# Last stage of a two-layer scan kernel: four skip sums of a group on VectorE, then its four gated products

## What was changed

The loop over the four blocks is split in two: first the four skip sums, then the four gated products. A wait for the gated products of the group before is added ahead of the first sum, except in the very first group. Operations, operands and buffers stay as they are.

```diff
                 def gated(g):
                     it, u = l * G + g, g % 2
                     v.wait_ge(po_in[u], (l * (G // 2) + g // 2) * 32 + 32)
+                    if it:
+                        v.wait_ge(yg_r, it * DC)
                     for m in range(DC):
                         v.wait_ge(po_mm, it * DC + m + 1)
                         v.scalar_tensor_tensor(out=yf[:, m, :], in0=xnp[:, u, m, :], scalar=Dsk[:, m, :], in1=PS[:, m, :],
                                                op0=ALU.mult, op1=ALU.add).then_inc(yf_r, 1)
+                    for m in range(DC):
                         v.wait_ge(yf_r, it * DC + m + 1 + DC)
                         v.tensor_tensor(yg[:, u, m, :], yf[:, m, :], sgp[:, u, m, :], ALU.mult).then_inc(yg_r, 1)
```

## The computation

```python
y = ys.transpose(1, 0, 2) + D * xn          # skip sum
return y * jax.nn.silu(gate) @ W_out.T      # gated product, projection
...
x = x + _L2_cond_ref(x, ...)
x = x + _L3_cond_ref(x, ...)
```

## Baseline

| | |
|---|---|
| median of 3 runs | 1807.28 us |
| profiled execution, its own time / span | 1808.23 / 1806.4 us |
| granted TensorE clock, mean of the span | 0.984 |
| PE, DVE, ACT, POOL busy | 93%, 90%, 72%, 38% |
| last stage of layer 2, 1727.0 to 1806.4: PE busy / DVE busy | 71.9 / 53.1 of 79.4 us |
| DMA share in 1742 to 1763, 1763 to 1782, 1782 to 1793 | 1.04, 0.97, 1.00 |
| skip sum, 128x512, 64 times | median 740 ns |
| gated product, 128x512, 64 times | median 691 ns |

### Its profile

How to read it: one execution, slowest core, us unless ns; L and a number is a source line. 1 busy time by engine, 2 the same in 40 slices (tenths; PEclk the granted TensorE clock), 3 DMA queues, 4 the chain that set the end, 5 groups by cost and what they waited for, 6 DMA issues and landing times.

```text
span 1806.4 us, 43811 instructions
## 1 busy us (share of the span) xinstructions
PE 1680.4 (93%) x14852; PEld 752.3 (42%) x14852; DVE 1628.6 (90%) x2492; ACT 1306.7 (72%) x2213; POOL 686.4 (38%) x702
## 2 busy tenths in 40 slices
PE   6999999999999999889999999999998899999998
PEld 3555555555554455332222224544453322222244
DVE  5899999999987999989999998779999899999976
ACT  5655555565546988889999992069898899999910
POOL 0223232232332232457666650012234576765500
PEclk9999999999999999899999999999998999999999
DMA  4000000000002444554555667624345545456677
GB/s 160 2 2 0 1 2 31 2 1 0 2 1 83 147 149 154 179 171 136 182 155 189 217 187 226 204 84 171 129 164 185 166 134 184 150 189 198 189 232 267
DMA packets 126312, 226.85 MB, mean 126 GB/s; under 512 B 35604, under 2 KB 61204, under 8 KB 117268
## 3 DMA queue, kind: packets, MB, share of 16 engines
q1 hardware_dynamic: 126200, 225.35, 38.0%
HBM read 141.95 MB, written 83.36 MB: 125 GB/s over the span
## 4 chain that ended last, share of the span: by engine, by line
ACT 25%; PE 18%; DVE 13%; issue 8%; DMA 2%; POOL 1%; DVEq 1%; ACTq 0%; SPq 0%; POOLq 0%
ACT R L1058 23%; PE PS L1173 5%; DVE q L2072 3%; PE PS L1563 3%; DMA sgp<-sg_d 2%; PE PS L1357 2%; PE PS L1514 2%; PE PS L1374 2%; DVE z L1912 2%; PE PS L1332 1%; PE PS L1497 1%; DVE xp L1750 1%; DVE acc L1754 1%; DVE z L1883 1%; DVE yf L2108 1%
## 5 line engine op out<-in xcount | busy, mean ns | idle before, releaser
L1058 ACT ACTIVATE R<-q,Ast 128x512 f32<-128x512 f32 x1016 | 632.9, 709 | 33.6 <-DVE q L2072 31.4
L2072 DVE SCALAR_TENSOR_TENSOR q<-R,PS 128x512 f32<-128x512 f32 x1008 | 610.1, 676 | 9.4 <-ACT R L1058 4.9
L629 POOL TENSOR_TENSOR Uw<-Ub,rowmask 96x512 bf16<-96x512 bf16 x256 | 335.5, 1345 | 143.3 <-PE PS L1497 131.1
L1497 PE MATMUL PS<-xq,Uw 97*128 97x512 bf16 x1024 | 326.7, 391 | 46.0 <-DVE q L2072 37.5
L1514 PE MATMUL PS<-q,Wy 128*32 128x512 f32 x2016 | 279.6, 610 | 0.4 <-DVE q L2072 0.4
L1173 PE MATMUL PS<-X,Win 128*128 (+1 forms) x512 | 237.1, 603 | 0.1
L1497 PEld LDWEIGHTS PS<-xq,Uw 97*128 97x128 bf16 x1024 | 84.8, 97 | 362.9 <-DVE q L2072 270.7
L1074 PE MATMUL PS<-xn,Wl 128*128 128x512 f32 x384 | 188.0, 614 | 0.7 <-DVE xn L1636 0.7
L550 POOL TENSOR_TENSOR ex<-ex,rs 128x1024 f32<-128x1024 f32 x32 | 76.8, 2402 | 164.2 <-DVE rs L1659 164.2
L1754 DVE SCALAR_TENSOR_TENSOR acc<-xp,Wc,acc 128x512 f32<-128x512 f32 x192 | 134.5, 748 | 2.6 <-DVE eC L1876 0.2
L1173 PEld LDWEIGHTS PS<-X,Win 128*128 128x128 f32 x512 | 91.6, 190 | 98.1 <-issue 97.4
(11 more groups left out here) (181 smaller groups left out, 2585.2 us busy)
## 6 DMA issues: line engine op xcount, KB each, us to landing
xq<-xpart_d SPq DMA_DIRECT2D x384, 192.0 KB
sg_d<-sg SPq DMA_DIRECT2D x16, 1024.0 KB, 5.2
xn_d<-z SPq DMA_DIRECT2D x16, 1024.0 KB, 4.0
y_d<-ys SPq DMA_DIRECT2D x64, 256.0 KB, 4.0
xnp<-xn_d SPq DMA_DIRECT2D x16, 1024.0 KB, 7.9
sgp<-sg_d SPq DMA_DIRECT2D x16, 1024.0 KB, 10.9
xpart_d<-xh SPq DMA_DIRECT2D x16, 512.0 KB, 2.9
xpart_d<-xmi SPq DMA_DIRECT2D x16, 512.0 KB, 3.7
```

Of the source, the lines that this page charges most:

```text
L629: pl.tensor_tensor(Uw[0:XROWS, h, w, :, :, :], Ub[0:XROWS, w, 0:N, ds(s0, CH)].rearrange("p n t -> p t n").unsqueeze(2).broadcast_to([XROW ...
L1058: act.activation((end if end and (h, t) == (1, CH - 1) else R)[:, w, :], q[:, t % 2, w, :], ACT.Relu, scale=Ast[:, h, w, t:t + 1], bias=CL ...
L1497: pe.matmul(PS[:, w, :], Uw[0:KROWS, h, w, t, :, :].rearrange("p b n -> p (b n)"), xq[0:KROWS, hb, w, s8 % XT, :], start=True, stop=True). ...
L2072: v.scalar_tensor_tensor(out=q[:, s8 % 2, w, :], in0=R[:, w, :], scalar=2 * CLIP, in1=PS[:, w, :], op0=ALU.min, op1=ALU.subtract).then_inc ...
```

## A guess before measuring

TensorE was taken to set the pace for most groups, DMA landings close behind, with one long stall starting each last stage. Layer 1 about -1.7 and layer 2 about -2.2 sum to -3.9, giving 1803.4 us, range 1801.3 to 1806.0.

## Measured

Run time stayed within half a per cent, down by 0.37%.

The changed kernel takes 1802.32 us, the median of 20 runs, against 1808.13 us of the kernel before in as many; the ratio is 0.9963, with a 95% interval of 0.9953 to 0.9973, which leaves out one slow run of the kernel before (2300.73 us). By the ratio that is 6.7 us faster (4.9 to 8.5); the two medians are 5.8 us apart. The two profiled executions, with spans of 1806.4 and 1801.4 us, are 5.0 us apart.

The account below looks back on a forecast made before the run.

Parts of the forecast that it names:

- can start 1.7 to 1.9 us earlier: Start of each last stage: with skip sums of 0.61 to 0.66 us each, outward(0) starts 1.7 to 1.9 us earlier.
- Part of the gain may fall in that slow stretch and be halved: outward(0), which took 8.13 us where a later one took 7.03: part of the start's gain may be halved there.
- The rest of the stage, PE-bound, keeps it: Last stage after outward(0): TensorE sets the pace, so the start's gain is kept; layer 1 about -1.7 us.
- limited by a landing that moves up by only 0.4: Layer 2, group 5: close sums bring outward(5) about 0.4 us sooner still, limited by its gates landing only 0.4 earlier.
- The second stall: Layer 2: group 5's gates land late, sums hold turn_y(6), and outward(5) starts at 1779.07 us.
- the loads go out sooner: Each group's eight operations take about 5.1 us instead of 5.5, so the next gate load is issued some 0.4 earlier.
- The added wait costs at most some 0.1 us: Between gated(0) and gated(1): the wait the change adds costs at most some 0.1 us.
- -1.7 and -2.2: Forecast changes of layer 1 and layer 2, in us, summing to -3.9.

## Looking back

### Why the prediction was right, and which of its steps were wrong

The forecast was 1803.4 us, 3.9 under before, with a range of 1801.3 to 1806.0; measured were 1802.32 us as the median of 20 runs, 0.9963 of before (0.9953 to 0.9973). The direction holds and the time lies in the range; the gain was larger than forecast, 5.8 us by the medians and 6.7 by the ratio. The path to it holds only in part: a gain at the start was sized nearly right, its fate was not.

**The main cause.** With the four skip sums in a row, they come 0.66 us apart instead of 1.38, and so do the free PSUM banks for which TensorE's transposes of the next group wait. That is worth time in two places. At the start of each last stage TensorE begins to project the first group 5.3 us after the scan's last copy (the VectorE copy just ahead of the stage) instead of 7.3 (7.8 and 7.9 in the profile before, where its clock fell). And in the groups whose gates land late, the projection can follow the landing by 3.4 us instead of 5.45. For group 5 in the profile before it was 5.45 in both layers; with the new order in the later groups alone 3.39 and 3.38.

The later of the two limits sets the end of the stage, TensorE's own chain from the start or the landing plus the work behind it. Removing the late landings isolates the first: with half of the gate loads left out, the alternating order has stages of 79.84 and 72.98 us, the new order everywhere 77.87 and 71.04, and the new order in the first group alone 77.88 and 71.20. With all loads, the new order in the first group alone began early and then met the late gates with sums 1.38 us apart: layer 1's stage took 83.1 us against 81.7 before, in the slowest of ten executions, layer 2's 75.8 against 76.4, and the time was 0.9986 of before (0.9971 to 1.0). With the new order in groups 1 to 7 alone it was 0.9984 (0.9966 to 1.0003). These two gains, about 2.5 and 2.9 us, are within their intervals of adding up to the whole, so the times do not show that the parts need each other; the limits are read from the traces.

**The first projection, outward(0), "can start 1.7 to 1.9 us earlier": nearly right.** Against starts of the alternating order without a slow clock, 7.34 us after the scan's last copy, it is 2.0 to 2.1; against the profile before, which the forecast was made from, it is 2.5 and 2.6, since there the last transposes ahead of it already ran at the slow clock.

**"Part of the gain may fall in that slow stretch and be halved": wrong, the other way round.** In the profile before, TensorE was busy 1.44 and 1.17 us of 2, in pieces between waits, and then the granted clock fell to 0.58; the first projection took 8.13 us. With close sums TensorE had no pauses between the transposes, the clock stayed at 1.00, and it took 7.13. The Trainium skill (TensorE: Matmul & The Clock Gate, section "Part 1: The HAM clock gate") says that activity decides between 1.2 and 2.4 GHz; the trace agrees in the two levels. But the fall is not part of every execution: three other kernels with the alternating start, profiled once each, kept the full clock in both layers, one of them with throwaway transposes in TensorE's waits. With those transposes the time was 0.9998 of before (0.9988 to 1.0008): the slow clock does not explain the gain of the change, though what it costs in an execution that has it stays open.

**"The rest of the stage, PE-bound, keeps it": the step that failed.** It took TensorE's chain for the limit of the stage; in the profile before, the late landings plus 5.45 us were level with it or past it. In layer 1 the projection of group 5 started 5.45 us after its gates landed, 0.3 us later than TensorE's chain alone would have had it, and the rest of the stage followed. It moved from 52.27 to 48.91 us after the scan's last copy: 1.3 us because the gates landed earlier in that execution (46.82 and 45.53) and 2.1 because the work behind the landing is shorter. In layer 2 of the profile before, the landing of group 6 set the end. Its projection moved from 62.43 to 61.24 us, with landings at 56.98 and 57.04. There the first projection ended 3.6 us earlier, but group 5's gates landed at 48.13 us where they had landed at 48.01; TensorE waited 2.03 us for them, and in the work behind that wait its granted clock fell to 0.50. Without that fall the projection of group 6 could have started at 57.04 + 3.4, so 60.4 us, an estimate from these landings. With half of the gate loads left out, the changed kernel's stage of layer 2 is 4.1 us shorter (71.04 against 75.18), and the new order is then worth 1.94 us there.

**The late group is "limited by a landing that moves up by only 0.4": wrong in what it took as fixed.** The second stall, at group 5 of layer 2, was seen rightly as a place where close sums help. But the forecast moved the projection only with the landing. What shrank was the time behind the landing, by 2 us. That the loads go out sooner held: in layer 1 the load for group 6 was issued 5.71 us after group 4's gates had landed in the kernel before and 5.22 after the change. Whether they also land sooner is not shown. Group 6 lands at 54.1 to 57.4 us with close sums in the later groups and at 55.0 to 59.0 with alternating ones, and the spread within each order is wider than 0.4. The DMA engines' share was already 0.97 to 1.04 through this stretch.

**"The added wait costs at most some 0.1 us": a little more, and without effect.** The first sum of group 1 starts 0.1 us after the last product of group 0 has ended, where before it started 0.1 us ahead of that end: some 0.2 us, once in each layer, while TensorE is busy with the first projection. In the other groups the residual stands between.

So the stages' shares in the two profiles were -3.3 and -1.2 us where -1.7 and -2.2 were forecast: two errors that in part offset each other, and that is luck. How the whole gain divides between start and later groups stays open; the two part changes have intervals of about 2.6 us and more on either side, and the trace gives one execution each.

### What to carry to other kernels

When one engine's result frees a buffer and also feeds its own next step, issue first the operations that free buffers and then the ones that only consume. Before counting a gain at a stage's start, ask what sets its end: for each late landing, add the work from there to the end, compare with the busy engine's own chain, and see which of the two the change shortens.

### What was not expected of the hardware

Two VectorE operations of 128x512 of which the second waits for the first stand 0.78 us apart, start to start (1729.06 to 1729.84 before); four without such a wait took 2.72, so 0.66 each. The Trainium skill (VectorE: DVE Perf Modes, section "The DRAIN you can't avoid") says that a semaphore after each of eight copies costs nothing extra. The rows agree for the signal: each of the four sums signals too. A next operation that needs the result of the one just before it stands 0.12 us further off.

The granted clock fell in some executions and not in others of the same order of work. At the start of the stage TensorE did pieces of 0.66 us with waits of 0.56 and 0.73 us between them. In both layers of the profile before, the clock then fell to 0.57 and 0.58. With half of the gate loads left out, or with the new order in the later groups alone, the same pieces, with waits the same to within 0.03 us, left it at 1.00. And the time at which a saturated run of loads lands varies by up to 4.9 us (group 6, 54.1 to 59.0 us) between the kernels profiled with all loads, one execution each, more than the change can be shown to move it.
